# Tables of edge counts in 16 bits instead of 32

**Profile.** How to read it: one execution, slowest core, us unless ns; L and a number is a source line. 1 busy time by engine, 2 the same in 40 slices (tenths; PEclk the granted TensorE clock), 3 DMA queues, 4 the chain that set the end, 5 groups by cost and what they waited for, 6 DMA issues and landing times.

```text
span 1112.0 us, 14475 instructions
## 1 busy us (share of the span) xinstructions
PE 1066.2 (96%) x5385; PEld 891.4 (80%) x5385; DVE 793.0 (71%) x1591; ACT 413.9 (37%) x647; POOL 417.4 (38%) x272
## 2 busy tenths in 40 slices
PE   6998999999999999999999998999979999999995
PEld 5776887777787777889999998887756878888774
DVE  7567888889989897317667776495479648876647
ACT  3331333434434343122332323361443415256652
POOL 6023488788788888212442330000010000410016
PEclk9999999999999999999999999999989999989998
DMA  9999978788977776799999742523242201588757
GB/s 322 400 331 383 327 181 145 193 218 208 223 193 147 196 140 161 169 244 219 271 261 252 170 126 99 208 83 126 60 80 89 76 2 59 223 281 277 235 180 258
DMA packets 94475, 217.34 MB, mean 195 GB/s; under 512 B 29978, under 2 KB 46173, under 8 KB 85947
## 3 DMA queue, kind: packets, MB, share of 16 engines
q1 hardware_dynamic: 39488, 137.19, 36.5%
q0 software_dynamic: 37504, 48.18, 21.8%
q10 hardware_dynamic: 17406, 30.97, 10.1%
HBM read 149.59 MB, written 66.71 MB: 195 GB/s over the span
## 4 chain that ended last, share of the span: by engine, by line
PE 78%; DVE 10%; DMA 6%; ACT 3%; issue 1%; ACTq 1%; POOLq 0%; SPq 0%; DVEq 0%
PE ps L583 65%; PE ps L891 3%; PE ps L928 3%; DVE rl L414 3%; DVE EQ L1578 3%; DMA stage<-in_w_e 2%; PE ps L855 2%; DMA stage<-in_w_rel 2%; DMA KR<-key_scratch 2%; PE ps L573 1%; ACT rh L405 1%; DVE V L1498 1%; ACT He L1106 1%; PE ps L939 1%; PE ps L906 1%
## 5 line engine op out<-in xcount | busy, mean ns | idle before, releaser
L2219 POOL DMA_INDIRECT adj_scratch<-cnt,idx x164 | 288.9, 1762 | 133.8 <-issue 43.6
L414 DVE TENSOR_TENSOR rl<-stage,rh 128x512 fp32r<-128x512 f32 (+1 forms) x264 | 213.4, 837 | 152.3 <-ACT rh L405 148.7
L405 ACT CAST rh<-stage 128x512 fp32r<-128x512 f32 (+1 forms) x264 | 180.4, 716 | 364.9 <-PE ps L583 242.8
L583 PE MATMUL ps<-rh,xTh 128*125 128x512 f32 x600 | 239.0, 398 | 5.7 <-ACT He L1106 4.6
L583 PE MATMUL ps<-rl,xTh 128*125 128x512 f32 x600 | 237.5, 396 | 0.0
L583 PE MATMUL ps<-rh,xTl 128*125 128x512 f32 x600 | 237.4, 396 | 0.0
L583 PE MATMUL ps<-rh,Ar 125*125 125x342 f32 x600 | 190.8, 323 | 5.4 <-issue 4.0
L583 PE MATMUL ps<-rl,Ar 125*125 125x342 f32 x600 | 190.3, 322 | 0.0
L583 PEld LDWEIGHTS ps<-rh,xTh 128*125 128x125 f32 x600 | 112.0, 187 | 35.9 <-ACT He L1106 7.2
L583 PEld LDWEIGHTS ps<-rh,xTl 128*125 128x125 f32 x600 | 112.1, 187 | 28.4
L583 PEld LDWEIGHTS ps<-rl,xTh 128*125 128x125 f32 x600 | 112.0, 187 | 27.4
(11 more groups left out here) (295 smaller groups left out, 1615.1 us busy)
## 6 DMA issues: line engine op xcount, KB each, us to landing
stage<-in_w_rel SPq DMA_DIRECT2D x22, 1024.0 KB, 6.4
stage<-h_scratch SPq DMA_DIRECT2D x24, 855.0 KB, 7.3
stage<-in_w_e SPq DMA_DIRECT2D x16, 1024.0 KB, 6.6
adj_scratch<-Z POOLq DMA_DIRECT2D x16, 767.0 KB, 20.1
adj_scratch<-Z SPq DMA_DIRECT2D x16, 767.0 KB, 16.1
h_scratch<-He ACTq DMA_DIRECT2D x40, 257.0 KB, 9.1
h_scratch<-He ACTq DMA_DIRECT2D x40, 256.0 KB, 4.7
KR<-key_scratch ACTq DMA_DIRECT2D x37, 256.0 KB, 6.5
```

The costliest lines, as they stand in the source:

```text
L405: e.copy(h, s).then_inc(*a_hi.up(*[("hi", t) for t in step(i)]))
L414: e.tensor_tensor(l, s, h.bitcast(F32), ALU.subtract).then_inc(*v_lo.up(*[("lo", t) for t in step(i)]))
L583: ins = e.matmul(ps[0:P, b, 0:width], a, m, start=first and n == 0, stop=last and n == len(parts) - 1, skip_group_check=again)
L2219: e.indirect_dma_start(accd[to], bass.IndirectOffsetOnAxis(ap=idx[:, n:n + 1], axis=0), cnt[:, n:n + 1], None, compute_op=ALU.add).then_in ...
```

**Timings so far.**

| | before |
|---|---|
| time, median of 3 runs | 1106.42 us (1106.4 to 1109.09) |
| profiled execution: its own time, its span | 1113.76 us, 1112.0 us |
| TensorE products (PE) busy | 1066.2 us, 96% |
| TensorE weight loads (PEld) busy | 891.4 us, 80% |
| VectorE (DVE) busy | 793.0 us, 71% |
| ScalarE (ACT) busy | 413.9 us, 37% |
| GpSimd (POOL) busy | 417.4 us, 38% |
| DMA | 217.34 MB, 94,475 packets, 195 GB/s on average |
| granted TensorE clock, mean | 0.982 |

**Reference program.**

```python
def _rgcn(x, edge_index, edge_type, weight, root, bias):
    src, dst = (edge_index[0], edge_index[1])
    msgs = x[src]
    out = x @ root + bias
    for r in range(weight.shape[0]):
        mask = (edge_type == r).astype(x.dtype)
        sums = jax.ops.segment_sum(msgs * mask[:, None], dst, num_segments=n)
        cnt = jax.ops.segment_sum(mask, dst, num_segments=n)
        mean = sums / jnp.maximum(cnt, 1.0)[:, None]
        out = out + mean @ weight[r]
    return out
...
x = x + _L0_gnn_ref(_layernorm(x, axis=-1), edge_index, edge_type_8, ...)
```

**Patch.** Both tables hold 16-bit unsigned integers. `Z` is written to them as 16-bit zeros, so that 8 transfers of the same size zero a table instead of 16. VectorE writes each group's counts once more as 16-bit integers into a new tile `cnt16` (capped at 1024, the mark of an earlier equal key), ahead of the indices of the group, and GpSimd's indirect DMAs take them from there. The matrices of each relation are loaded and accumulated as 16-bit integers, and ScalarE's copy to `Ar` turns them into floats. A branch for very large counts, not taken with these inputs, loads them by DMAs that convert to float32.

```diff
-    accd = [nc.dram_tensor(f"adj_scratch{i}", (ACCN, 1), F32, kind="Internal").ap() for i in range(2)]
+    accd = [nc.dram_tensor(f"adj_scratch{i}", (ACCN, 1), U16, kind="Internal").ap() for i in range(2)]
...
+        sb("hole5", [128, 512], F32, phx)
+        cnt16 = sb("cnt16", [128, TILES], U16, phx)
+        phx.close()
...
-        adj_zeros = [[t.rearrange("(p a b) o -> p a (b o)", p=128, a=16)[:, a, :] for a in range(16)] for t in accd]
+        adj_zeros = [[t.rearrange("(p a b) o -> p a (b o)", p=128, a=8)[:, a, :] for a in range(8)] for t in accd]
...
-        acb = [AT128[:].rearrange("p c i -> p (c i)").bitcast(F32), acb1[:]]
+        acb = [a.bitcast(U16)[:, 0:C * N] for a in (AT128[:].rearrange("p c i -> p (c i)"), acb1[:])]
...
-                if 6 <= g < 10:
+                if 6 <= g < 8:
                     on.wait_ge(*at("Z"))
                     for a in range(4 * (g - 6), 4 * (g - 5)):
-                        e.dma_start(adj_zeros[1][a], Z[:]).then_inc(*d_zero[1].up(("adj zero", 1)))
+                        e.dma_start(adj_zeros[1][a], Z[:].bitcast(U16)).then_inc(*d_zero[1].up(("adj zero", 1)))
...
+                e.tensor_scalar(cnt16[:, cols], cnt[:, cols], EARLIER, None, ALU.min).then_inc(*v_row.up(("count", g)))
...
-                on.wait_ge(*at("cnt", g))
+                on.wait_ge(*at("count", g))
...
-                    e.indirect_dma_start(accd[to], bass.IndirectOffsetOnAxis(ap=idx[:, n:n + 1], axis=0), cnt[:, n:n + 1], None,
+                    e.indirect_dma_start(accd[to], bass.IndirectOffsetOnAxis(ap=idx[:, n:n + 1], axis=0), cnt16[:, n:n + 1], None,
                                          compute_op=ALU.add).then_inc(*d_acc[to].up(("added", g)))
```

More of the change, by code:

```diff
@@ L11 @@
 I32 = mybir.dt.int32
+U16 = mybir.dt.uint16
 I8 = mybir.dt.int8
@@ L440, in gnn_ffn_kernel @@
         adjacency = lambda r, i: bass.AP(accd[i].tensor, r * N, [[RI, 128], [P * RI, C], [1, N]])
-        acb = [AT128[:].rearrange("p c i -> p (c i)").bitcast(F32), acb1[:]]
+        acb = [a.bitcast(U16)[:, 0:C * N] for a in (AT128[:].rearrange("p c i -> p (c i)"), acb1[:])]
         acr = [a.rearrange("p (c i) -> p c i", c=C) for a in acb]
+        counts_in = acb1[:].rearrange("p (c i) -> p c i", c=C)
         flat = Atot128[:].rearrange("p c i -> p (c i)")
@@ L1044, in many_products @@
                     for j in range(C):
-                        ins = e.matmul(ps[0:1, o, 0:nn], onesf[0:P, 0:1], acb[1][0:P, j * N + n0:j * N + n0 + nn], start=j == 0, stop=j == C - 1)
+                        ins = e.matmul(ps[0:1, o, 0:nn], onesf[0:P, 0:1], acb1[0:P, j * N + n0:j * N + n0 + nn], start=j == 0, stop=j == C - 1)
                 ins.then_inc(*f_pe.up(("f counts", r)))
@@ L1052, in many_products @@
                     for way in (5, 6):
-                        edges = (acb[1] if way == 5 else ar_flat(0).bitcast(F32))[0:P]
+                        edges = (acb1 if way == 5 else ar_flat(0).bitcast(F32))[0:P]
                         for k in range(C):
@@ L2110, in many_vector @@
                     on.wait_ge(*at("f spread", r - 1, 1, 6, C - 1))
-                e.tensor_copy(ar_flat(0), acb[1]).then_inc(*f_dve.up(("f ar", r)))
+                e.tensor_copy(ar_flat(0), acb1[:]).then_inc(*f_dve.up(("f ar", r)))
                 if r == 0:
-                    e.tensor_copy(flat, acb[1]).then_inc(*f_dve.up(("f total", r)))
+                    e.tensor_copy(flat, acb1[:]).then_inc(*f_dve.up(("f total", r)))
                 else:
                     on.wait_ge(*at("f total", r - 1))
-                    e.tensor_tensor(flat, flat, acb[1], ALU.add).then_inc(*f_dve.up(("f total", r)))
+                    e.tensor_tensor(flat, flat, acb1[:], ALU.add).then_inc(*f_dve.up(("f total", r)))
                 on.wait_ge(*at("f counts", r))
@@ L2202, in pool @@
             for place in adj_zeros[0][0:2]:
-                e.dma_start(place, Z[:]).then_inc(*d_zero[0].up(("adj zero", 0)))
+                e.dma_start(place, Z[:].bitcast(U16)).then_inc(*d_zero[0].up(("adj zero", 0)))
             on.wait_ge(*at("key sum"))
@@ L2318, in many_pool @@
                     on.wait_ge(*at("f total", r - 1))
-                e.dma_start(acr[1], adjacency(r, 0)).then_inc(*d_fa.up(("f adj first", r)))
+                e.dma_start(counts_in, adjacency(r, 0)).then_inc(*d_fa.up(("f adj first", r)))
                 on.wait_ge(*at("f adj first", r))
-                e.dma_start(acr[1], adjacency(r, 1), accum_op=ALU.add).then_inc(*d_fa.up(("f adj", r)))
+                e.dma_start(counts_in, adjacency(r, 1), accum_op=ALU.add).then_inc(*d_fa.up(("f adj", r)))
                 before = None
```

**After the run.** The edit hardly moved the run time (-0.45%).

| | before | after |
|---|---|---|
| time, median of 20 runs each | 1109.55 us (1106.27 to 1115.88) | 1104.13 us (1102.09 to 1108.76) |
| ratio | | 0.9955, 95% interval 0.994 to 0.997 |
| profiled execution: own time, span | 1113.76, 1112.0 us | 1103.43, 1101.7 us |
| DMA | 217.34 MB | 191.92 MB |

The kernel became 0.45% faster: by the ratio 5.0 us of 1109.55, between 3.3 and 6.7 us. Over 20 runs the kernel before has a median 3.1 us above that of its first three runs, from which the predicted time was counted, so the gain is the number to compare and not only the time.

A forecast was written before the change was run, and what follows sets the result against it. TensorE was taken as the limit nearly all the time from 60 to 560 us, so only its waits could be won. The terms 4.6 + 1.7 - 0.4 = 5.9 us gave 1100.5 us, range 1096.5 to 1106.0 us.

The forecast's parts named there:

- TensorE's wait of 4.6 us and the clock's dip of up to 1.7 us go: 60 to 560 us: TensorE's 4.6 us waiting for h copies goes, and a clock dip worth 1.7 us at most.
- The keys and weights should land 5 to 10 us earlier, which is more than the wait.: Before the 4.1 us wait: weights (12.48 us) and a key window (19.89 us) land 5 to 10 us earlier.
- At 384 GB/s 32 us of a full DMA system, all of it before about 115 us.: Before about 115 us: dropping 16 zeroing transfers, 12.6 MB, frees 32 us of a full DMA system at 384 GB/s.
- 41 small VectorE operations at 0.17 us, 1.9 us over eleven windows, 0.4 us of the gain: Before 168 us: small VectorE operations on the chain add some 1.9 us over eleven windows, costing perhaps 0.4 us of gain.
- The 2-byte scatter and the halved loads of the matrices change nothing: After 168 us: TensorE is busy throughout, so halved loads change nothing; slower scatter must first use GpSimd's 10.7 idle us in 50.
- The way to the other side: Up to 168 us: VectorE sets the stretch, dip stays, new operations add 1.9 us: 1108.3 us; no separate chance given.

**Why the prediction was right, and where one step of it was not.**

The main cause: the tables in 16 bits need half the zeroing, and the 8 transfers (6.3 MB) that GpSimd no longer issues from its queue at about 23 to 27 us let a load of weights land in 5.0 us instead of 12.5 us. ScalarE starts on these weights at 53.4 us instead of 62.7 us, VectorE behind it gets its keys 8 us earlier, and a stop of TensorE of 4.1 us between 104 and 112 us is gone. With GpSimd's zeroing alone put back to its old size the kernel took 1109.81 us (ratio to before 0.9997, 0.9976 to 1.0018), with SyncE's alone put back 1105.15 us (0.9961, 0.9935 to 0.9987). With both put back and all else left in 16 bits it took 1111.62 us (1.0013, 0.9991 to 1.0035).

- **The size.** The forecast was 5.9 us less; the ratio gives 5.0 us (3.3 to 6.7). The time of 1104.13 us lies in the range of 1096.5 to 1106.0 us, 3.6 us above the point of 1100.5 us, mostly as the base of three runs (1106.42 us) was low: over 20 runs the kernel before took 1109.55 us.
- **TensorE's wait of 4.6 us and the clock's dip of up to 1.7 us go.** Right. Before, TensorE stood for 0.6 us between 76 and 80 us and 4.1 us between 104 and 112 us, and its products came at intervals of 0.43 us instead of 0.23 us after that, nine of them, 1.7 us in all, the granted clock being at its lower level of 1.2 GHz (0.50 of full speed in the stretch from 111 to 113 us). These are the first two products behind the stop (in brackets the idle time before):

```profile
110.05 0.62 PE L583 MATMUL ps<-rh,xTh 128*125 128x512 f32 x1 [4.07 <-ACT He L1106]
110.47 0.63 PE L583 MATMUL ps<-rl,xTh 128*125 128x512 f32 x1
```

  After, there is neither: the clock is 1.00 from 56 to 140 us. Together this is 6.4 us; 0.5 us came back as small waits between 112 and 170 us, which leaves 5.9 us of the 6.2 us that the trace gained between 40 and 168 us.
- **"The keys and weights should land 5 to 10 us earlier, which is more than the wait."** The times came out: the weights were there 9.3 us earlier, the slow window of keys 8.1 us earlier (93.9 instead of 102.0 us), 1.8 us of each from the start of the kernel. But the reason, that both transfers would be quicker with fewer bytes beside them, is the step that failed in one half. The load of weights at 50 us did take 7.5 us less. The window of keys took 18.5 us after, 19.89 us before, and VectorE sat 5.5 us for it instead of 6.9 us. It came earlier because it was asked for 6.7 us earlier, as ScalarE and VectorE had the lead of the earlier load. With SyncE's zeroing put back alone the window took 19.38 us, VectorE went on at 94.85 us, and TensorE was busy 27.91 of 28 us; with GpSimd's alone put back VectorE went on at 101.57 us, and TensorE stood 4.1 us. The forecast gave the two transfers no price of their own; of the two the one 30 us further up was the cause. That the sum came near all the same is in part luck: it only counted the wait, whichever transfer stood behind it.
- **"At 384 GB/s 32 us of a full DMA system, all of it before about 115 us."** The bytes are right (12.6 MB, 32.7 us), not the end: SyncE's last four transfers before were issued from 109.9 us on and took about 15 us to land. And only half of the bytes had a price. The 6.3 MB that SyncE no longer issues stood between 91 and 112 us before; put back alone, at 84.6 to 105.6 us, they cost nothing that can be measured.
- **41 small VectorE operations at 0.17 us, 1.9 us over eleven windows, 0.4 us of the gain.** Their length was right and their price wrong: each takes 0.16 us, but it runs between `kd` and the index operation `idx` that depends on it, where VectorE had nothing to do. In all 41 windows `idx` starts 0.2 us behind `kd` in both kernels, and the next operation follows 0.27 to 0.28 us behind `kd` for the most part, so the term is nothing. One window before and one after (start, us, what):

```profile
80.25 0.16 DVE L1582 SCALAR_TENSOR_TENSOR kd<-cnt,kd 128x4 f32<-128x4 f32 x1
80.45 0.17 DVE L1585 TENSOR_TENSOR idx<-kd,dum 128x4 int32<-128x4 f32 x1
80.53 0.68 DVE L414 TENSOR_TENSOR rl<-stage,rh 128x512 fp32r<-128x512 f32 x1
...
83.11 0.16 DVE L1587 SCALAR_TENSOR_TENSOR kd<-cnt,kd 128x4 f32<-128x4 f32 x1
83.19 0.16 DVE L1589 TENSOR_SCALAR cnt<-cnt 128x4 uint16<-128x4 f32 x1
83.31 0.16 DVE L1591 TENSOR_TENSOR idx<-kd,dum 128x4 int32<-128x4 f32 x1
83.39 0.68 DVE L418 TENSOR_TENSOR rl<-stage,rh 128x512 fp32r<-128x512 f32 x1
```

- **The 2-byte scatter and the halved loads of the matrices change nothing.** Right, within what the runs can tell: the kernel that kept both and zeroed as much as before gained 1.0 us at most, by the lower end of its interval. An indirect DMA holds GpSimd for a median of 1700 ns after and 1704 ns before. From 550 to 600 us the DMA share fell from 0.99 to 0.74, but TensorE had been busy for all 50 us already. ScalarE's copy of a matrix takes 2.80 us from 16-bit as from 32-bit counts.
- **The way to the other side**, that VectorE and not the DMA sets the stretch up to 168 us, fell where it mattered: the chain from 37.65 to 100.8 us is now TensorE alone, and the dip is gone. From there to 160 us the chain still runs through VectorE and ScalarE for the most part, but TensorE stood only 0.5 us for them.

**What to carry to other kernels.**

When a transfer is late in the chain just before a stop, look further up for who used up the lead of the engines between: there a load in a shared stretch can cost more than the transfer that was last. Filling memory in bulk from one queue takes time of the DMA engines from the loads on the others long after it was issued (here the last zeros landed 39.8 us after their issue), so halving its bytes can pay even if what waits for the fill itself is not the limit. Moving the fill to a time in which the splitting engines are ahead may do the same, but was not tried. And halved traffic in a stretch where the matmul engine was already busy throughout was worth nothing here, although the DMA share fell from 0.99 to 0.74.

**What the runs showed of the hardware that was not expected.**

TensorE's products changed from half to full rate at different moments at the start. The first products, from 13.2 to 14.0 us on, come at intervals of 0.43 us and then of 0.23 us. The change from one to the other was at about 18.0 us before, and at once, at 13.4 us, after. The granted clock is given as 1.00 for all of this time, so the clock is read here from the intervals alone; 0.43 us is what a product took at a granted clock of 0.50 from 111 to 113 us. Together with a start 0.6 us earlier, and less some 0.7 us of small waits, this makes the 1.8 us that the trace of after gains ahead of 40 us. In the four experiments the change was at about 18.8 us (both tables' zeroing put back), 14.8 us (SyncE's alone), 18.5 us (GpSimd's alone) and 15.0 us (the zeros in twice as many pieces of half the size). The three late ones are the kernels with GpSimd's full-size zeroing. But no zeros are issued before 17.5 us in any trace, and by then the early kernels had changed already, so the zeros can't have caused the difference within that execution. Whether it is chance in six traces or has another reason was not tried, and it stays open whether some of the 5.0 us comes from it; the stop and the slow products behind it are enough for the 5.0 us without it. The Trainium skill, "TensorE: Matmul & The Clock Gate", section "Part 1: The HAM clock gate (the "warmup" mystery)", tells of these two rates, half and full, and of the slow one after a start; the intervals of 0.43 and 0.23 us agree.

VectorE's conversion to 16-bit integers, 128 x 4 elements, took 0.16 us by its record, but put between two dependent operations it lengthened their sequence by nothing: the second of them started 0.2 us behind the first with it and without it.
